# Attention pipelined across batch ends, and feed-forward layers moved into the next attention's prologue

### What is the reference?

```python
x = x + big_attention(layernorm(x))           # 16 heads of 128, causal
x = x + ffn(layernorm(x))
x = x + differential_attention(layernorm(x))  # 16 heads, two softmaxes of depth 8 each
x = x + ffn(layernorm(x))                     # the same weights again
x = x + splat_attention(layernorm(x))         # 16 heads of 16, two softmaxes
x = x + moe(layernorm(x))
x = x + rope_attention(layernorm(x))          # 16 heads of 16
x = x + moe(layernorm(x))

def ffn(x, weight, bias, gamma, beta):
    w_q = clip(round(weight / (mean(abs(weight)) + 1e-5)), -1, 1)
    return einsum("bsi,oi->bso", layernorm(x) * gamma + beta, w_q) + bias

# splat attention, the terms made of the 128 splats (16 heads x 8) alone
diff  = x - positions
gauss = exp(-0.5 * sum(diff * diff) / scales ** 2)
dirp  = tanh(einsum(diff, directions / (norm(directions) + 1e-8)))
```

### What was edited?

Four things. The big attention no longer drains at a batch's end: the next batch is normalised while this one's second head runs, its transposes and projections stand in the last head's unit, and this batch's output is added in the next batch's first unit. Only x of batch 0 is loaded ahead of it. The feed-forward layers are no stages any more: in the attention that follows, each batch first goes through fills `fT` and `fy` some slots before its own `xT`; the two layer norms become one (`twice`), and gamma and beta go into the weights and the bias. The strip masks are made once, by the first attention that needs them. The splat sums are taken with one splat per partition and spread by a matmul with ones. Weight loads are waited for where they are first used.

```diff
 build_constants
-            sp.dma_start(c.x[:, 0:B * TURN].rearrange("p (b t d) -> p b t d", b=B, t=NT),
-                         x_dram.rearrange("b (t p) d -> p b t d", p=P)).then_inc(x_loaded.sem, 16)
+            sp.dma_start(c.x[:, 0:TURN].rearrange("p (t d) -> p t d", t=NT),
+                         x_dram[0].rearrange("(t p) d -> p t d", p=P)).then_inc(x_loaded.sem, 16)
...
 Norm.moments
+        grow, floor = (1.0 + LN_EPS, LN_EPS * LN_EPS) if twice else (1.0, LN_EPS)
+        nc.vector.tensor_scalar(c.var_eps[:, :], c.mean_var[:, :, 1], grow, floor, ALU.mult, ALU.add).then_inc(self.var_ready.sem, 1)
...
-def build_ffn(c, w_dram, bias_dram, affine_dram):
...
 build_big_attention
+        def each_unit(eng, start, unit, end):
+            start()
+            for b in range(B):
+                first, last = b * pairs, (b + 1) * pairs - 1
+                for slot in (0, 1):
+                    unit(first, slot, opens=b if slot == 0 else None, follows=b if slot == 1 else None)
+                with eng.Fori(first + 1, last) as g:
+                    for slot in (0, 1):
+                        unit(g, slot)
+                for slot in (0, 1):
+                    unit(last, slot, closes=b if slot == 1 else None)
+            end()
...
 TensorE, unit
+                if crosses:
+                    transpose_x(closes + 1, (QV, K))
+                    values(*before)
+                    pe.wait_ge(norm.xT_ready.sem, norm.xT_ready.at(closes + 1, KD))
                 if not last:
                     pe.wait_ge(w_loaded[slot_next].sem, w_loaded[slot_next].at(g_next, 16))
                     project(slot_next, 0)
-                if not first:
+                if not first and not crosses:
                     values(*before)
...
+                if follows is not None:
+                    bias_rows(follows)
                 if not first:
-                    add_head(before[0], g + (-1 if slot == 0 else 0), 1 - slot, False)
+                    add_head(before[0], g + (-1 if slot == 0 else 0), 1 - slot, opens is not None)
...
 ScalarE, unit
+                if crosses:
+                    norm.scalar(act, closes + 1, (QV, K))
+                    copy_o(u + -1, 1 - slot)
...
 VectorE, unit
+                if opens:
+                    add_heads(opens - 1)
+                if follows is not None and follows < B - 1:
+                    next_norm(follows + 1)
...
 GpSimd
+                if b == 0:
+                    pool.dma_start(c.x[:, TURN:B * TURN].rearrange("p (b t d) -> p b t d", b=B - 1, t=NT),
+                                   x_dram[1:B].rearrange("b (t p) d -> p b t d", p=P)).then_inc(x_rest.sem, 16)
...
 build_strips
+    fed = kind != "rope"
     MOMENTS, NORMED, FIRST_T, PROJECT = {"rope": (-44, -42, -38, -34), "differential": (-60, -57, -52, -48),
                                          "splat": (-92, -89, -84, -80)}[kind]
+    FED_MOMENTS, FED_NORMED, FED_T, FED_Y = (MOMENTS - at for at in ((19, 16, 11, 7) if kind == "splat" else (18, 15, 10, 6)))
...
     for b in range(B):
         start = batch_slot(b)
+        if fed:
+            plan += [(start + FED_T + k, "fT", b, k) for k in range(KD)]
+            plan += [(start + FED_Y + 2 * half, "fy", b, half) for half in range(2)]
         plan += [(start + FIRST_T + k, "xT", b, k) for k in range(KD)]
...
+    make_masks = not c.masks_made
+    c.masks_made = True
...
+            for n in ffn_loaded:
+                sp.dma_start(ffn_in[n], ins[n]).then_inc(ffn_loaded[n].sem, 16)
...
-            for j in range(HG):
+            for j in range(HG if make_masks else 0):
                 for part in range(NT):
                     sp.dma_start(future[STRIP * j:STRIP * (j + 1), part, :], c.causal[STRIP * part:STRIP * (part + 1), :])\
                       .then_inc(future_loaded.sem, 16)
...
 TensorE, fill
+                elif what == "fy":
+                    if part == 0:
+                        wait_drained(pe, "fT", b, KD - 1)
+                        after(pe, ffn_ready, 1)
+                    nc.tensor.matmul(bank, c.ones[:, :], ffn_bias[:, :], start=True, stop=True)
+                    for t in (2 * part, 2 * part + 1):
+                        for k in range(KD):
+                            last = nc.tensor.matmul(bank[:, (t % 2) * D:(t % 2 + 1) * D],
+                                                    c.xnT[:, k, t * P:(t + 1) * P], scaled_w[:, k, :],
+                                                    start=False, stop=(k == KD - 1), skip_group_check=True)
...
 VectorE, per slot
+                    if fed and slot == batch_slot(b) + FED_MOMENTS:
+                        norm.moments(dve, turn_of(b, True), b, twice=True)
+                    if fed and slot == batch_slot(b) + FED_NORMED:
                         if b:
                             after(dve, m_filled, number["xT", b - 1, KD - 1] + 1)
-                        norm.rows(dve, b)
+                        norm.rows(dve, turn_of(b, True), b)
+                    if slot == batch_slot(b) + MOMENTS:
+                        if fed:
+                            wait_drained(dve, "fy", b, 1)
+                        norm.moments(dve, turn_of(b, False), b)
...
+                if fed and first_of(FED_MOMENTS):
+                    sum_weights()
+                if fed and first_of(FED_NORMED):
+                    make_ternary()
...
 splat, VectorE
-                link(nc.vector.tensor_tensor(work, raw_pos, raw_pos, ALU.mult))
-                link(nc.vector.reduce_sum(half_p2[:, :], by_splat, axis=AX.X))
...
+                nc.vector.tensor_tensor(by_splat[:, 0, :], raw["pos"][:, :], raw["pos"][:, :], ALU.mult)
...
+                nc.vector.reduce_sum(splat_cols[:, :], by_splat[:, :, :], axis=AX.X).then_inc(sums_ready.sem, 1)
...
-STAGES = ("big", "ffn", "differential", "ffn", "splat", "moe", "rope", "moe")
+STAGES = ("big", "differential", "splat", "moe", "rope", "moe")
```

More of the change, by code:

```diff
@@ L573, in start, with transpose_x, unit @@
                     nc.tensor.matmul(c.bank[:, bank, :], c.ones[:, :], bo[:, :], start=True, stop=True)
-                pe.wait_ge(norm.xT_ready.sem, norm.xT_ready.at(b, KD))
-                pe.wait_ge(w_loaded[0].sem, w_loaded[0].at(b * pairs, 16))
+            def transpose_x(b, banks):
+                pe.wait_ge(norm.xn_ready.sem, norm.xn_ready.at(b, NT))
+                norm.tensor(pe, banks)
+            def start():
+                transpose_x(0, (TB, OTB))
+                pe.wait_ge(norm.xT_ready.sem, norm.xT_ready.at(0, KD))
+                pe.wait_ge(w_loaded[0].sem, w_loaded[0].at(0, 16))
                 project(0, 0)
                 project(0, 1)
-                pe.wait_ge(qk_ready.sem, qk_ready.at(b * H0, 1))
+                pe.wait_ge(qk_ready.sem, qk_ready.at(0, 1))
                 project(0, 2)
-            def unit(g, slot, first, last):
+            def unit(g, slot, opens=None, follows=None, closes=None):
                 u = g * 2 + slot
+                first, last, crosses = opens == 0, closes == B - 1, closes is not None and closes < B - 1
                 g_next, slot_next = following(g, slot)
@@ L611, in unit, with end @@
                     project(slot_next, 2)
-            def end(b):
-                u = b * H0 + (H0 - 1)
+            def end():
+                u = B * H0 - 1
                 transposes(u, NT - 1)
                 values(u, 1)
-                add_head(u, b * pairs + (pairs - 1), 1, True)
+                add_head(u, B * pairs - 1, 1, True)
             pe.wait_ge(bo_loaded.sem, bo_loaded.at(0, 16))
-            each_turn(pe, start, unit, end)
+            each_unit(pe, start, unit, end)
         @block.scalar
@@ L665, in _ @@
             act.sem_inc(qk_ready.sem, 4)
-            each_turn(act, start, unit, lambda b: copy_o(b * H0 + (H0 - 1), 1))
+            each_unit(act, start, unit, lambda: copy_o(B * H0 - 1, 1))
         @block.vector
@@ L698, in copy_pT, with start, next_norm, add_heads @@
                   .then_inc(pt_ready.sem, 1)
-            def start(b):
-                scale_bias(b * pairs, 0, b * H0)
-                copy_v(b * H0, 0)
-            def unit(g, slot, first, last):
+            def start():
+                norm.moments(dve, 0)
+                norm.rows(dve, 0)
+                scale_bias(0, 0, 0)
+                copy_v(0, 0)
+            def next_norm(b):
+                if b == 1:
+                    dve.wait_ge(x_rest.sem, x_rest.at(0, 16))
+                norm.moments(dve, b)
+                dve.wait_ge(norm.xT_filled.sem, norm.xT_filled.at(b - 1, KD))
+                norm.rows(dve, b)
+            def add_heads(b):
+                dve.wait_ge(head_added.sem, head_added.at(b * H0, H0))
+                for half in range(2):
+                    xs = c.x_cols(b, half * 512, 512)
+                    last = nc.vector.tensor_tensor(xs, xs, c.bank[:, Y0 + half, :], ALU.add)
+                last.then_inc(y_added.sem, 1)
```

(169 more changed lines are left out.)

299 lines of the change are left out of this document (94 added, 205 removed).

### What does the profiler show before the change?

One profiled execution on the slowest core, in us unless ns is written; L12 is line 12 of the kernel. 1 busy time (PEld: TensorE's weight loads), 2 busy tenths in 40 slices (PEclk: granted clock), 3 DMA queues, 4 the chain that ended last, 5 costly groups with the idle time before them and its releaser, 6 DMA issues. The chain is left out here.

```text
span 3863.4 us, 59724 instructions
## 1 busy us (share of the span) xinstructions
PE 3546.8 (92%) x23540; PEld 2152.1 (56%) x23540; DVE 1805.0 (47%) x5895; ACT 1094.6 (28%) x2238; POOL 270.1 (7%) x323
## 2 busy tenths in 40 slices
PE   8989899995799999559999998999997998899998
PEld 5656566663466665336666555444444665544444
DVE  4544445445365564446556434333335554333333
ACT  2323233331054454014454442000001444200000
POOL 0000000001011121101101000000000000000000
PEclk9999999997699998569999778999998998999999
DMA  2111111110000000010000001112210001012121
GB/s 68 44 41 44 38 48 43 43 43 8 13 2 2 2 2 2 6 42 1 2 2 2 1 2 57 30 32 44 32 14 13 2 2 53 9 30 45 31 32 31
DMA packets 35522, 92.30 MB, mean 24 GB/s; under 512 B 7012, under 2 KB 12260, under 8 KB 32744
## 3 DMA queue, kind: packets, MB, share of 16 engines
q1 hardware_dynamic: 32232, 80.82, 8.8%
q0 software_dynamic: 3072, 8.39, 0.7%
HBM read 69.93 MB, written 2.10 MB: 19 GB/s over the span
## 5 line engine op out<-in xcount | busy, mean ns | idle before, releaser
L2103 DVE CUSTOM_DVE_ANT_0 splat_added<-bank,splat_mask 128x384 f32<-128x384 f32 (+3 forms) x512 | 230.7, 488 | 203.0 <-PE bank L1799 201.5
L2103 DVE CUSTOM_DVE_ANT_0 differential_added<-bank,differential_mask 128x384 f32<-128x384 f32 (+3 forms) x512 | 231.7, 488 | 154.9 <-PE bank L1799 148.3
L1799 PE MATMUL bank<-splat_k_strip,splat_q_strip 32*128 32x128 f32 (+7 forms) x1024 | 279.5, 499 | 6.3 <-DVE splat_tops L2103 5.7
L1799 PE MATMUL bank<-differential_k_strip,differential_q_strip 32*128 32x512 f32 (+3 forms) x1024 | 263.7, 495 | 12.8 <-DVE differential_q_rows L2103 12.0
L1828 PE MATMUL bank<-differential_top_strip,differential_k_strip 32*128 32x512 f32 (+3 forms) x1024 | 271.6, 490 | 0.0
L1828 PE MATMUL bank<-splat_q_strip,splat_k_strip 16*128 16x512 f32 (+7 forms) x1024 | 271.1, 468 | 0.0
L696 DVE COPY big_pT<-bank 128x128 f32<-128x128 f32 (+3 forms) x256 | 125.7, 491 | 290.1 <-PE bank L546 289.0
L523 PE MATMUL bank<-x_normed_T,big_w 128*128 128x512 f32 x512 | 251.8, 617 | 0.0
L1901 ACT ACTIVATE splat_pT<-bank 128x512 f32<-128x512 f32 (+1 forms) x384 | 188.7, 524 | 212.5 <-PE bank L1828 209.8
L2594 ACT ACTIVATE moe_silu<-bank 128x512 f32<-128x512 f32 x64 | 38.2, 597 | 738.9 <-PE bank L2489 738.9
L1901 ACT ACTIVATE differential_pT<-bank 128x512 f32<-128x512 f32 (+1 forms) x384 | 185.6, 525 | 190.3 <-PE bank L1828 189.3
(11 more groups left out here) (377 smaller groups left out, 6861.8 us busy)
## 6 DMA issues: line engine op xcount, KB each, us to landing
big_w<-in_big_w SPq DMA_DIRECT2D x64, 449.0 KB, 3.2
moe_w<-in_moe_w SPq DMA_DIRECT2D x16, 1248.0 KB, 5.6
moe_rep<-moe_softT SPq DMA_DIRECT2D x128, 128.0 KB
big_wo<-in_big_wo POOLq DMA_DIRECT2D x64, 128.0 KB, 2.3
moe_sw<-in_moe_shared SPq DMA_DIRECT2D x2, 1088.0 KB, 5.4
x_resid<-in_x SPq DMA_DIRECT2D x1, 2048.0 KB, 8.3
out<-x_resid SPq DMA_DIRECT2D x1, 2048.0 KB, 7.5
splat_pT<-in_splat_pos SPq DMA_DIRECT2D x1, 1024.0 KB, 7.1
```

What stands on the lines that cost most here:

```text
L1799: last = nc.tensor.matmul(bank[:, at:at + (i + 1) * P], queries[rows, i * P:(i + 1) * P], keys[rows, 0:(i + 1) * P], start=True, stop=True)
L2103: last = nc.vector.tensor_tensor_reduce(scratch, bank[:, at:at + width], mask[:, T - width:T], 1.0, -3e38, ALU.add, ALU.max, top)
```

### What were the times without the change?

| what | before |
|---|---|
| median of 3 runs | 3861.7 us |
| the profiled execution: its own time, and its span | 3865.12 us, 3863.4 us |
| busy: PE, DVE, ACT, POOL | 92%, 47%, 28%, 7% |
| mean granted TensorE clock, as a share of full speed | 0.925 |
| PE waits for `ffn_abs_sum` (L337), 2 times | 46.8 us |
| PE waits for `all_xn` (L358), 8 times | 33.2 us |
| PE waits for `differential_future`, `rope_future` (DMA), once each | 16.9 us, 16.5 us |
| PE waits for `splat_pT` (DMA of `in_splat_wk_out`), once | 14.8 us |
| one feed-forward half batch at full clock: bias rows, then 8 matmuls (L409, L412) | 1.17 us, 1.99 us |
| granted clock from 2100 to 2300 us, in the splat attention | 0.79 |

### What did the forecast say?

TensorE was taken to set the pace wherever it has work, so gains lie where it stands at stage or batch borders: 44 + 7 + 52 + 67 + 10 = 180 us, less 20 for stalls, forecast 3702 us, range 3650 to 3755.

### Faster or slower?

The changed kernel takes 3750.82 us (median of four, 3743.37 to 3755.51) against 3864.73 us for the kernel before (now the median of four): a ratio of 0.97, 95% interval 0.9686 to 0.9714, 114 us less.

| stretch, by TensorE's own work | before | after | difference |
|---|---|---|---|
| start to the first head's output projection | 47.02 | 40.82 | -6.2 |
| first to last output projection of the big attention (63 steps) | 858.25 | 826.12 | -32.1 |
| from there to the differential attention's x transposes | 109.56 | 36.04 | -73.5 |
| these to the end of its output projection | 563.1 | 591.5 | +28.4 |
| from there to the splat attention's x transposes | 120.8 | 26.8 | -94.0 |

A forecast was written before the change was run, and what follows sets the result against it.

The forecast's parts named there:

- One batch in the open: Feed-forward layers before the differential and splat attentions: batch 0 alone exposed, estimated 32 us each, saving 74 and 89 us.
- A border of the big attention: Big attention, between batches: a border costs 21.6 us, pipelined some 7 us; about 14.5 us saved at each of three, 44 us.
- The start: Kernel start: loading only batch 0 first and taking the bias rows off gives about 7 us of the 14.40.
- The RoPE attention: RoPE attention: it no longer waits 16.5 us for its masks, worth about 10 us.
- The other three batches' feed-forward work: Moved into the attention strips at about 7.4 us of TensorE time a batch, costing 22 us per layer.
- stalls: In the strips: 20 us taken off the gain for in-order stalls that the added fills bring.
- the clock as the way to be slower: Strips: fills' waits sink the clock to about 0.75, near 290 us more, about 3990 us; slower by over 0.2%: 0.03.

### Why the prediction held in its direction and range, and was too high in its gain

The forecast was 3702 us, a gain of 160; the gain is 114 us, the time 4 us inside the upper end of the forecast range of 3650 to 3755, with one execution of four just beyond it (3755.51). That the range held is partly luck: a kernel of the same work, its splat attention moved by some 4 us, took from 3716 to 3763 us.

The main cause of the measured outcome is the folding of the feed-forward layers into the attentions that follow. Before, TensorE needed 109.6 us from the start of its last big-attention projection to the differential attention's transposes, and 120.8 us from the differential to the splat attention's; with one batch instead of four in the open, the masks' loads off the path and the splat sums short, it needs 36.0 and 26.8 us. That is 167.5 us, of which 93.8 us came back in the two attentions. With the big attention put back as it was, this folding, with the masks made once and the shorter splat sums, took the kernel from 3868.95 to 3788.67 us; those three were not run apart.

- *One batch in the open costs some 32 us per layer, and 74 and 89 us are saved.* Right: 73.5 and 94.0 us.
- *A border of the big attention, from one batch to the next, costs 21.6 us and will cost 7.* Off by size. The 21.6 came from the distance between the transposes of batches 0 and 1, 225.6 us, which counts batch 0's start at the low clock (eight transposes took 1.97 us there and 1.04 at batch 1): its first output projection came 32.6 us after its transposes, batch 1's 29.6. Between output projections a border cost 18.2 us ((858.25 - 63 x 12.756) / 3). After the change, with the end of the last batch taken apart (its last two output projections stand 9.67 instead of 13.89 us from each other), it costs 8.9 us, because VectorE, which works in order, normalises a batch in the middle of a unit, and TensorE waits 3.6 us for `big_pT`; after two of the three waits its matmuls ran slower for a while as well (4.64 and 3.93 us for eight that take 2.42). The first to last projection gained 32 us where 44 were forecast.
- *The start gives 7 us.* 6.2 us. *The RoPE attention, no longer waiting for its masks, gives 10 us.* 9.7 us for all that follows the splat attention.
- *The other three batches' feed-forward work, placed as fills between the attention's strips (the score and value matmuls of four heads at once), costs 22 us per layer, and stalls cost 20 us in all.* This is the step that failed. In the differential attention it held: 28.4 us, against 22 of work and some 10 of stalls. The splat attention became 65.4 us longer. 13.7 of these lie ahead of its first scores (33.8 us from its transposes to these before, 47.6 after), since batch 1's fills stand there in the open, behind a wait of 3.32 us and half of them at the low clock (3.78 us for eight matmuls that take 1.99 at full clock). Its strips became 52.6 us longer: some 14 are the fills of batches 2 and 3 and 39 are the clock, which was full through most of these strips before and falls in every batch after.

What the forecast missed is that the full clock of the splat strips was not a property of their work. It had the clock as the way to be slower, and tied it to waits that the fills would bring. The falls need no fill, and no wait beyond the 0.33 us that the kernel before has at the same place: with some x transposes of the splat attention issued again, 3.9 us of work that writes the same values again and moves the strips, the kernel before lost 51.6 us; with the same addition the changed kernel ran at 3716 and 3722 us in two executions and at 3762 us in two. In the execution at 3722 us, whose trace shows no fall within the batches, the gain over 3868.95 us, the kernel before as run beside it, is 147 us, near the forecast.

Open is which moments are good and how to hold them: with 8 us of repeated transposes, meant to avoid the falls, the changed kernel took 3742.95 us, not the 3705 to 3720 us that were expected. That the stretches in which the clock falls are those of matmuls on 16 rows is read from the forms that run there, not tested, and a remedy that makes these stretches denser was not tried.

### What carries over to other kernels?

Work that leaves an exposed stage for a stretch in which TensorE is full is paid at TensorE's price, so count the exposed time saved against the busy time added; here 167.5 us against about 22 us a layer of work, and 93.8 us in all with the clock. Where a stretch runs small matmuls at the full clock, look whether a like stretch falls to the low one elsewhere in the same trace, as the last 125 us of the splat strips did here before the change (granted 0.77): then its full clock is not to be counted on, and a change that only shifts it can, as here, win or lose some 40 to 50 us. Before a border's cost is read from two starts, take them at the same clock.

### What did the runs show of the hardware?

In the splat strips of the changed kernel the granted clock of TensorE fell with TensorE busy: 17.77 of 18.10 us in the step in which it fell first (granted 0.72), after a step in which it had worked all of 13.30 us. Most of what runs there is matmuls on 16 and 32 rows of the array. The Trainium skill, "TensorE: Matmul & The Clock Gate", section "Why this matters for your kernels", advises against idle gaps between bursts of matmuls if the clock is to stay up. In these strips that did not suffice: the one gap in the step was 0.33 us, and the same step of the kernel before has the same gap and kept the full clock. Where TensorE did wait in the changed kernel, 3.6 us for `big_pT` in each of three batches of the big attention, the trace agrees with that advice two times of three: the eight matmuls after the wait took 4.64 us (granted 0.50), 3.93 and 2.42 us.

The same instructions at the same pace kept the clock in one kernel and lost it in another, and one kernel had both levels of time in different executions (3716.27 us at a mean clock of 0.944, 3762.53 us at 0.929). So a difference of 40 to 50 us between two versions of this kernel can be a matter of where the strips stand.
